# A gated layer in Strassen-like units: a longer run, another order, and two of four weight sums on GpSimd

**Trace summary.** How to read it: one execution, slowest core, us unless ns; L and a number is a source line. 1 busy time by engine, 2 the same in 40 slices (tenths; PEclk the granted TensorE clock), 3 DMA queues, 4 the chain that set the end, 5 groups by cost and what they waited for, 6 DMA issues and landing times.

```text
span 2857.7 us, 44332 instructions; the slowest of 8 cores (2849.6 to 2857.7 us)
## 1 busy us (share of the span) xinstructions
PE 2779.7 (97%) x15114; PEld 1289.7 (45%) x15114; DVE 1467.1 (51%) x1959; ACT 956.7 (33%) x1139; POOL 181.3 (6%) x344
## 2 busy tenths in 40 slices
PE   5999999999999999999999999999999999999999
PEld 2455544444444444444444444444444444444444
DVE  5343444467766443355444474887444446344374
ACT  5799999992322111111111100453111111111110
POOL 0000000111110000000000001111000000000000
PEclk9999999999999999999999999999999999999999
DMA  7011112446655444465444487454444565445474
GB/s 173 17 28 24 28 32 35 101 107 146 92 104 93 100 97 97 97 141 100 97 96 97 97 219 173 69 87 78 97 98 98 100 133 118 100 100 100 100 171 124
DMA packets 107204, 283.11 MB, mean 99 GB/s; under 512 B 28656, under 2 KB 46320, under 8 KB 87536
## 3 DMA queue, kind: packets, MB, share of 16 engines
q0 software_dynamic: 48704, 201.94, 39.1%
q1 hardware_dynamic: 58288, 78.35, 9.0%
HBM read 438.91 MB, written 34.73 MB: 166 GB/s over the span
## 4 chain that ended last, share of the span: by engine, by line
PE 88%; DVE 5%; issue 3%; ACT 2%; DMA 1%; DVEq 0%; SPq 0%; ACTq 0%; POOLq 0%
PE ps_f L1657 59%; PE ps_f L909 7%; PE ps_f L1599 6%; PE ps_f L987 5%; PE ps_f L1688 5%; PE ps_f L878 3%; ACT pbuf L1059 2%; PE ps_f L833 1%; PE ps_f L819 1%; DMA xr<-xtm 1%; DVE mat L2132 1%; DMA den<-sO 0%; DVE usum L1974 0%; PE ps_f L1406 0%; DVE lnacc L457 0%
## 5 line engine op out<-in xcount | busy, mean ns | idle before, releaser
L1657 PE MATMUL ps_f<-mat,wsum 128*128 128x512 bf16 x5760 | 1256.4, 379 | 5.0 <-DVE c2buf L2140 3.3
L1657 PEld LDWEIGHTS ps_f<-mat,wsum 128*128 128x128 bf16 x5760 | 563.2, 98 | 686.0 <-issue 8.0
L1059 ACT ACTIVATE pbuf<-ps_f,cneg 128x1024 bf16<-128x1024 f32 x512 | 520.3, 1137 | 52.2 <-PE ps_f L909 42.4
L1657 PE MATMUL ps_f<-mat,raw 128*128 128x512 bf16 x2304 | 509.0, 379 | 0.0
L1657 PEld LDWEIGHTS ps_f<-mat,raw 128*128 128x128 bf16 x2304 | 225.4, 98 | 271.8
L909 PE MATMUL ps_f<-pbuf,v_sb 64*128 64x512 bf16 x2048 | 325.5, 376 | 4.7 <-DVE sO L1200 0.4
L2173 DVE TENSOR_TENSOR c2buf<-ps_f,c2buf 128x512 f32<-128x512 f32 x72 | 49.8, 691 | 508.7 <-PE ps_f L1657 508.7
L1875 ACT ACTIVATE btile<-ps_f,sh_sb 128x512 bf16<-128x512 f32 x64 | 44.0, 687 | 605.7 <-PE ps_f L1657 605.6
L878 PE MATMUL ps_f<-q_sb,k_sb 64*128 64x512 bf16 x1024 | 201.2, 377 | 9.9 <-ACT pbuf L1059 9.2
L909 PEld LDWEIGHTS ps_f<-pbuf,v_sb 64*128 64x128 bf16 x2048 | 121.0, 93 | 103.8 <-issue 39.5
L2124 DVE TENSOR_TENSOR c1buf<-ps_f,c1buf 128x512 f32<-128x512 f32 x72 | 49.8, 691 | 203.8 <-PE ps_f L1657 203.8
(11 more groups left out here) (179 smaller groups left out, 2282.0 us busy)
## 6 DMA issues: line engine op xcount, KB each, us to landing
raw<-h POOLq DMA_DIRECT2D x126, 1024.0 KB, 10.6
raw<-w POOLq DMA_DIRECT2D x124, 256.0 KB, 4.5
raw<-w POOLq DMA_DIRECT2D x16, 1024.0 KB, 12.7
bsp<-btile SPq DMA_DIRECT2D x60, 256.0 KB, 11.5
mat<-bsp SPq DMA_DIRECT2D x8, 1920.0 KB, 11.8
xr<-xtm SPq DMA_DIRECT2D x16, 512.0 KB, 7.8
xres<-xst POOLq DMA_DIRECT2D x32, 256.0 KB, 5.0
x2r<-x2hbm SPq DMA_DIRECT2D x32, 256.0 KB, 10.0
```

Of the source, the lines that this page charges most:

```text
L1059: sc.activation(pbuf[:, (it % NPB) * 1024:(it % NPB + 1) * 1024], ps_f[:, (it % 2) * 1024:(it % 2 + 1) * 1024], AF.Exp, bias=cneg[:, u:u + ...
L1657: ins = t.matmul(dst, wt[:, k * 128:(k + 1) * 128], mat[:, k * 512:(k + 1) * 512], start=(start and k == 0), stop=(k == NP - 1), skip_grou ...
```

**Timings so far.**

| what | before |
|---|---|
| profiled execution | 2859.26 us |
| span of its slowest core | 2857.7 us |
| TensorE matmul busy | 2779.7 us (97%) |
| VectorE busy | 1467.1 us (51%) |
| ScalarE busy | 956.7 us (33%) |
| GpSimd busy | 181.3 us (6%), 344 instructions |
| chain that ended last | PE 88%, DVE 5%, issue 3%, ACT 2%, DMA 1% |

**Computes.**

```python
x = x + attn(layernorm(x))        # 16 heads of 64, softmax(q k^T / 8) v, output projection
h = layernorm(x)
h = silu((h @ w1.T) * s1) * ((h @ w2.T) * s2)   # gated layer, 1024 -> 4096, ternary weights
h = gelu((h @ h1.T) * sh1)                      # 4096 -> 4096
h = gelu((h @ h2.T) * sh2)                      # 4096 -> 4096
x = x + (h @ w3.T) * s3                         # 4096 -> 1024
```

**Modification.** The run of seven-product units begins at pair 9 instead of 11 in the first half (pair 1 in the second half, as before). The weight sums 2 and 3 of a pair go to GpSimd, ahead of the requests for the next pair's tiles; sums 0 and 1 stay on VectorE, which takes them first in a pair. The addition of block 21 of a pair's w1 unit moves behind them, and its silu moves with it. Operand sums, token sums and the last layernorm pieces are placed otherwise, the weight sums S6 and S7 of h1's first group come after the last operand sums, and at each boundary the sum for T7 is made in two parts, of which the product waits for the second before its matmul 8. (The diff leaves out the old place of weight_sum, whose body was the same with VectorE for e and one semaphore for all four sums, and the declaration of the semaphore ug.)

```diff
@@ -552,7 +552,7 @@
             stages.append(("w3", hf, dict(cur), list(free), None, g0))
             g0 += NP3
         GH = 2 * NP + NP3
-        RUN0 = (11, 1)
+        RUN0 = (9, 1)
         runs = [[(i, w, "N" if i == NP - 1 else "S")
                  for i in range(RUN0[hf], NP) for w in range(2)] for hf in range(2)]
         ORDER = {"S": ("11", "22", "12", "21"), "N": ("11", "12", "21", "22")}
...
@@ -1319,7 +1319,7 @@
                         v.tensor_mul(q_sb[64:128, o:o + 512], sO[x][64:128, :], pbank(1)[64:128, :]
                                      ).then_inc(sem["ml"], 1)
 
-                    while late_applies and late_applies[0] < KD:
+                    while late_applies and late_applies[0] < KD - 3:
                         late_apply()
                     keep_block(NB - 1)
                     for x in range(2 * NPI, 16):
...
@@ -1391,6 +1391,38 @@
                         o = (col % 4) * 128
                         ins = t.matmul(pbank(1 if col >= 4 else 3)[:, o:o + 128], both, ident_f, start=True, stop=True)
                     ins.then_inc(sem["dspr"], 1)
+
+                def weight_sum(e, hf, u, x):
+
+                    i = runs[hf][u][0]
+                    n_w = 2 if runs[hf][u + 1][2] == "S" else 1
+                    idx = hf * 4 * NP + 4 * i
+                    o = 8192 + (idx % 8) * 1024
+                    a = raw[:, o:o + 4096].rearrange("p (m w h c) -> p m w h c", m=2, w=2, h=2)
+                    a11, a12, a21, a22 = (a[:, m, 0:n_w, h] for m in range(2) for h in range(2))
+                    us = usum.rearrange("p (x w c) -> p x w c", x=4, w=2)[:, :, 0:n_w]
+                    base = 2 * seven_pair(hf, u)
+                    old = seven_before(hf, u)
+                    if old is not None:
+                        if x == 1:
+                            e.wait_ge(sem["p6"], seven_no(hf, u))
+                        elif x == 0:
+                            e.wait_ge(sem["p5"], seven_no(hf, u))
+                        else:
+                            e.wait_ge(sem["r22" if x == 2 else "r12"], unit_no(hf, old) + 1)
+                    if x in (0, 2):
+                        for y in (0, 2) + ((1, 3) if n_w == 2 else ()):
+                            e.wait_ge(sem["wl%d" % ((idx + y) % 8)], 16 * ((idx + y) // 8 + 1))
+                    if x == 2:
+                        e.tensor_sub(us[:, 2], a11, a21).then_inc(sem["ug"], 1)
+                    elif x == 0:
+                        e.tensor_add(us[:, 0], a21, a22).then_inc(sem["us"], 1)
+                    elif x == 1:
+                        e.wait_ge(sem["us"], base + 1)
+                        e.tensor_sub(us[:, 1], us[:, 0], a11).then_inc(sem["us"], 1)
+                    else:
+                        e.wait_ge(sem["us"], base + 2)
+                        e.tensor_sub(us[:, 3], a12, us[:, 1]).then_inc(sem["ug"], 1)
 
                 def w12_first(t, c, nn):
 
...
@@ -1525,9 +1557,15 @@
                             for q in range(4):
                                 wtile(hf, hf * 4 * NP + q)
                         for q in range(4, 4 * NP):
+                            if q % 4 == 0 and q // 4 > RUN0[hf]:
+                                u = 2 * (q // 4 - 1 - RUN0[hf])
+                                if u == 0:
+                                    g.wait_ge(sem["ln1"], 16)
+                                weight_sum(g, hf, u, 2)
+                                weight_sum(g, hf, u, 3)
                             wtile(hf, hf * 4 * NP + q)
-                            if hf == 0 and q % 4 == 3 and 11 <= q < 11 + 4 * 8:
-                                early_piece((q - 11) // 4)
+                            if hf == 0 and q % 3 == 0 and 9 <= q < 9 + 3 * 8:
+                                early_piece((q - 9) // 3)
                         g.wait_ge(sem["r21"], unit_no(hf, len(runs[hf]) - 2))
                         g.wait_ge(sem["r22"], unit_no(hf, len(runs[hf]) - 2))
                         top(pg + 1)
...
+                        done = 2 * (seven_pair(hf, u) + 1)
                         if x == 0:
                             idx = tile[0]
                             t.wait_ge(sem["wl%d" % (idx % 8)], 16 * (idx // 8 + 1))
@@ -1628,19 +1666,19 @@
                             ubank_free(t, hf, u, 1)
                             half_product(ubank(u, 1), wslot(tile[0])[:, 512:1024], at_[:, 1, :, 0], True, "r11")
                         elif x == 2:
-                            t.wait_ge(sem["us"], done - 1)
+                            t.wait_ge(sem["us"], done)
                             t.wait_ge(sem["k1"], sn + 1)
                             half_product(ubank(u, 0), usum_of(1, w), ts[:, 1], False, "p6")
                         elif x == 3:
-                            t.wait_ge(sem["us"], done - 3)
+                            t.wait_ge(sem["ug"], done - 1)
                             ubank_free(t, hf, u, 2)
                             half_product(ubank(u, 2), usum_of(2, w), ts[:, 2], True, "r22")
                         elif x == 4:
-                            t.wait_ge(sem["us"], done - 2)
+                            t.wait_ge(sem["us"], done - 1)
                             t.wait_ge(sem["k2"], sn + 1)
                             half_product(ubank(u, 0), usum_of(0, w), ts[:, 0], False, "p5")
                         elif x == 5:
-                            t.wait_ge(sem["us"], done)
+                            t.wait_ge(sem["ug"], done)
                             t.wait_ge(sem["k3"], sn + 1)
                             half_product(ubank(u, 0), usum_of(3, w), at_[:, 1, :, 1], False, "r12")
                         else:
...
@@ -1769,10 +1807,11 @@
                             t.wait_ge(sem["S7"], g + 1)
                             t.wait_ge(sem["x1s"], g + 1)
                             if first:
-                                t.wait_ge(sem["bkT7"], lb + 1)
+                                t.wait_ge(sem["bkT7"], 2 * lb + 1)
                             if fresh:
                                 t.wait_ge(sem["t12"], t12)
-                            product(bank(g, "X"), ssum("S7"), mats[mi["T7"]], False, "m7")
+                            product(bank(g, "X"), ssum("S7"), mats[mi["T7"]], False, "m7",
+                                    (sem["bkT7"], 2 * lb + 2) if first else None, 8)
 
                 @blk.scalar
                 def _(sc):
...
@@ -1834,6 +1873,8 @@
                                     unit_copy(hf, u - 1, 2)
                                 if cur[2] == "S":
                                     unit_copy(hf, u, 0)
+                                if u >= 2 and runs[hf][u - 2][1:] == (0, "S"):
+                                    unit_silu(hf, u - 2, "21")
                                 if prev[1:] == (0, "S"):
                                     unit_silu(hf, u - 1, "22")
                                     unit_silu(hf, u - 1, "12")
@@ -1846,8 +1887,6 @@
                                     unit_silu(hf, u, "11")
                                     if cur[2] == "N":
                                         unit_silu(hf, u, "12")
-                                if prev[1:] == (0, "S"):
-                                    unit_silu(hf, u - 1, "21")
                             continue
                         for i in range(NP3 if lay == "w3" else NP):
                             g = gb + i
...
-                    def token_sums(hf):
+                    def token_sums(hf, xs):
...
+                        for x in xs:
+                            a, b = ((b12, b11), (b22, ts[:, 0]), (b22, b12), (b21, ts[:, 1]))[x]
+                            if x in (1, 3):
+                                v.wait_ge(sem["ts"], 4 * hf + (1 if x == 1 else 2))
+                            v.tensor_sub(ts[:, x], a, b).then_inc(sem["ts"], 1)
...
@@ -2015,13 +2022,10 @@
                                         v.wait_ge(sem["xsp"], 16)
                                     else:
                                         v.wait_ge(sem["m7"], GH)
-                                        for w in ("o12", "o21", "o22", "o11"):
-                                            v.wait_ge(sem[w], 16 * NP3)
                                         v.wait_ge(sem["xn1"], 16)
-                                    token_sums(hf)
-                                if q == 2 * RUN0[hf] - 1:
-                                    for x in (2, 0, 1, 3):
-                                        weight_sum(hf, 0, x)
+                                        for w in ("b12", "b21", "b22", "b11"):
+                                            v.wait_ge(sem[w], GH)
+                                    token_sums(hf, (0, 1))
                                 v.wait_ge(sem["w2"], steps_before(c + 1))
                                 v.wait_ge(sem["silu"], steps_before(c + 1))
...
@@ -2059,14 +2063,20 @@
                                     ln_newton(v, 1, b)
```

(44 more changed lines are left out.)

**Effect.** Run time went up by 1.2%.

The kernel became slower: ratio 1.0124 (95% interval 1.0105 to 1.0142), median 2897.91 us against 2862.22 us; the profiled execution took 2894.38 us, its slowest core 2892.8 us.

The account below looks back on a forecast made before the run. TensorE was taken to bound the kernel, working 2779.7 of 2857.7 us. Matmuls -3.5, entry waits -2 and sum waits -1 gave -6.5 us, so 2855.5 us, range 2846 to 2869.

Parts of the forecast that it names:

- two sums fit beside the requests: In a 12.1 us pair, GpSimd's two sums, 1.4 to 2.0 us, fit beside tile requests, delaying the first about half a pair.
- Removed for certain, 16 matmuls: In the first gated layer, two more pairs take seven half-size products instead of eight, 0.216 us a matmul: -3.5 us.
- 3 for the waits together: TensorE's waits in the units: 2 us back at the entries (btile, mat) and 1 us less on weight sums.
- The sum waits stay about as they are: TensorE's 6.9 us of waits for weight sums stay nearly as they are in most pairs, 1 us less over all.
- its rival: VectorE and GpSimd block each other on SBUF sums, costing 17 pairs about 1 us each; most of the 0.25 for slower.
- The entry waits, 2 us back: Of 1.8 us (btile) and 1.7 us (mat), 2 us come back by split token sums and the reordered entry.
- The waits before the subtractions at layer boundaries (L2140) stay: The 3.3 us there stay, because halving the T7 sum frees a product, not VectorE.
- The way to the other side: VectorE loses up to 2 x 2 us a pair to GpSimd: +17 us against -5.5, 2873 us; most of slower's 0.25.

**Why the prediction was wrong.**

Forecast was 2855.5 us (2846 to 2869), a small gain; measured was a ratio of 1.0124, 2897.91 us.

**The main cause.** The requests for the next pair's tiles stood, on GpSimd, behind two sums that need the previous pair's tiles. So landing, sums, requests and the next landing became one closed loop, longer than the time in which TensorE uses a pair of tiles. In the profile it is made of 0.7 + 2.4 us of VectorE's sums, 2.1 us of GpSimd's, about 2.3 us of requests and 7.5 to 8.6 us until the last tile is there: 14.9 and 15.9 us in two neighbouring pairs, 14.8 on average over the second half, where a pair took 12.7 us before. TensorE's wait for the sums went from 6.9 to 31.2 us. That such a loop suffices was shown with all four sums on VectorE and GpSimd only waiting for them before it requests: ratio 1.0131, with a loop of 15.2 us and no sum stretched. Without that wait the same kernel had 0.9981, and with a wait for the first two sums only, an estimated loop of 9.9 us, 0.9991.

**What has a share in it.** The blocking of the two engines makes the loop itself longer. GpSimd's second sum starts 3.4 us after landing; with its first one at the 2.12 us that it takes alone, it could start after some 2.2 us. By this estimate, from the times of the sums, about 1.2 of the 2.1 us that the loop is longer than a pair come from the blocking; no run parts the two. Why the last tile lands later than in the kernel without GpSimd sums, 7.5 to 8.6 us after its request against 6.7, stays open. With one of GpSimd's sums moved behind all four requests the loop was gone and the kernel still took 2901.44 us, ratio 1.0138: TensorE then waited 24.3 us for that sum, which now began too late, and 15.5 us for VectorE's.

**The step that failed** is the sentence that two sums fit beside the requests and delay "the first request of a pair by about half a pair, the rest by little". I had weighed the busy time of GpSimd (two sums in 12.1 us) and the moment at which slots come free, and not followed the dependence from the requests back to the previous landing, which made 14.8 us a pair where I counted 12.1. (Before the change a pair lasted 12.7 us, so this term was short as well.) The sums' own length was also taken too short, 1.4 to 2.0 us; they took 2.1 to 2.6. The Trainium skill ("GPSIMD Engine Reference", 3.1 Elementwise) gives 4497 ns for a sum of 2048 fp32 elements, by which 1024 elements would be an estimated 2.2 us; the trace comes near it, in bf16, with 2.12 us for the sum that nothing held.

**Removed for certain, 16 matmuls:** right, 15098 against 15114. With all sums on VectorE and the rest of the change left in, the kernel took 2860.49 us against 2864.91, ratio 0.9981, a gain of about 5 us (0.0019 of the time) where 3.5 were forecast for the matmuls and 3 for the waits together. That the total is near is partly luck: the sum waits fell by 3.6 us, to 3.3, while 7.9 us of waits for VectorE's additions were new.

**The sum waits stay about as they are:** wrong, 31.2 us against 6.9. Even without the loop the two engines hold each other up, as the prediction had named for its rival. VectorE's sums, both inputs in SBUF, took 1.5 to 2.6 us where a GpSimd sum held them and 0.69 alone. The Trainium skill ("SBUF — State Buffer", Who interferes with whom) says just that of instructions with two SBUF inputs; this trace agrees, also in that VectorE's additions with one input in PSUM kept 0.67 to 0.69 us beside GpSimd's sums. With both GpSimd sums behind the first of the four requests, where the tiles were in time in most pairs, the kernel took 2882.42 us, ratio 1.0068; with all four sums on VectorE it had 0.9981. So once the loop is off the chain, the GpSimd sums themselves still cost about 0.9% of the time. The two causes aren't two separate sums of time: the blocking lengthens the loop while the loop sets the pace, and sets the pace itself, at 13.4 us a pair, once it doesn't. Requests from another engine's queue, which would part them, were not tried.

**The entry waits, 2 us back:** about right. The 1.8 us before the first unit of the second half and the 1.7 us at the two entries into h1 are gone, with 1.0 us new at the first half's first unit and 0.4 us in a later pair.

**The waits before the subtractions at layer boundaries (L2140) stay:** right, 3.3 us before and 3.7 after.

**Not foreseen:** moving three pieces of the first layernorm behind the last attention blocks makes TensorE wait 5.1 us for them, while 2.0 and 0.6 us of other waits there vanish. Step 7 of the gated layer comes 3.8 us later; which part of that is due to these pieces wasn't tried alone.

**The way to the other side** was named as VectorE losing up to 4 us a pair to GpSimd, 2873 us. The direction and one mechanism were there. VectorE's sums lost 1.2 to 1.9 us a pair, less than named; the time came out 25 us above, because the loop had not been named.

**What to carry to other kernels.**

Before arithmetic is put on the engine that requests the transfers, follow the chain from one landing to the next: landing, sums, requests, landing. If it is longer than the time in which the tiles are used, it sets the pace, however idle the engine looks (GpSimd was busy 84 of 185 us here). Keep at least one request ahead of what depends on the last landing (here this took back a little under half of the loss), or leave the arithmetic on an engine that requests nothing; and don't pair sums of SBUF operands on VectorE and GpSimd at the same time.

**What the runs showed of the hardware.**

- Beside a GpSimd sum, a VectorE sum of 128x1024 bf16 from SBUF took up to 2.6 us instead of 0.69, and a gate of 128x512 with both inputs in SBUF 3.02 instead of 0.75. It goes both ways: GpSimd's sum 2 took 2.62 us when it began 0.05 us after VectorE's sum, and 2.12 when it began first.
- Four requests in a row brought their last tile 7.5 to 8.6 us after the last request in the two pairs followed above, with sums on GpSimd, and 6.7 us without; the median landing went from 4.5 to 5.8 us. Why it is longer with the sums was not tried.
- With more idle time in the units the granted clock fell from 1.00 to 0.98 in that stretch. Matmuls on usum took 385 ns in the mean, against 379, and over the kernel PE was busy 6.9 us longer with 16 matmuls, or 3.5 us, less: about 10 us of the 35. In the kernel whose requests only waited for the four sums it was 0.95 over 1800 to 1985 us, against 1.00 without the wait. So the loss shows partly as idle time and partly as slower matmuls behind it. That a full clock would give the second part back is not shown: where no matmul lies in the loop, faster ones would only wait longer for the sums.
